# Graph attention: the dense score products use three PSUM banks and run three chunks ahead of the weight transposes

### Which function is being tuned?

```python
Xq = (H @ W_lin.T).reshape(bt, n, h, dh)
Xv = (H @ W_val.T).reshape(bt, n, h, dh)
e = jnp.einsum('behd,hd->beh', leaky_relu(Xq[:, src] + Xq[:, dst], 0.2), a)
e = e + jnp.log(A0[src, dst] + EPS)[None, :, None]
e_t = e.transpose(1, 0, 2)
m = jax.ops.segment_max(e_t, src, num_segments=n)
ex = jnp.exp(e_t - m[src])
denom = jax.ops.segment_sum(ex, src, num_segments=n)
attn = ex / denom[src]
Y = jax.ops.segment_sum(attn[..., None] * Xv[:, dst].transpose(1, 0, 2, 3), src, num_segments=n)
return Y.transpose(1, 0, 2, 3).reshape(bt, n, d) @ W_out.T
```

### What does the change do?

The dense products cycle through PSUM banks 0, 1 and 6 in place of 0 and 1, and PE runs `dense(0)` to `dense(2)` first, then `dense(k+3)` ahead of `turn_weights(k)`. The counts that tell PE when a bank has been read are shifted by one.

```diff
+    def dense_bank(k):
+        return bank((0, 1, 6)[k % 3])
...
-                                mm = pe.matmul(bank(k % 2), part[j][:, e, :], pairs[:, e, k * 512:(k + 1) * 512],
+                                mm = pe.matmul(dense_bank(k), part[j][:, e, :], pairs[:, e, k * 512:(k + 1) * 512],
...
-                    dense(0)
-                    dense(1)
+                    for k in range(3):
+                        dense(k)
                     for k in range(CHUNKS):
-                        if k + 2 < CHUNKS:
-                            dense(k + 2)
+                        if k + 3 < CHUNKS:
+                            dense(k + 3)
                         turn_weights(k)
...
-                dve.sem_inc(dense_in, 2)
+                dve.sem_inc(dense_in, 3)
...
-                        tt(x, bank(k % 2).rearrange("p (n m) -> p n m", m=N),
+                        tt(x, dense_bank(k).rearrange("p (n m) -> p n m", m=N),
                            log_a[:, k * 512:(k + 1) * 512].rearrange("p (n m) -> p n m", m=N), ALU.add)\
                             .then_inc(dense_in, 1)
-                        dve.wait_ge(dense_in, v + 3)
+                        dve.wait_ge(dense_in, v + 4)
```

### What did one profiled run look like?

One profiled execution on the slowest core, in us unless ns is written; L12 is line 12 of the kernel. 1 busy time (PEld: TensorE's weight loads), 2 busy tenths in 40 slices (PEclk: granted clock), 3 DMA queues, 4 the chain that ended last, 5 costly groups with the idle time before them and its releaser, 6 DMA issues. The chain is left out here.

```text
span 3520.2 us, 42720 instructions
## 1 busy us (share of the span) xinstructions
PE 2619.1 (74%) x11746; PEld 1336.2 (38%) x11746; DVE 1724.9 (49%) x5598; ACT 973.6 (28%) x1654; POOL 346.8 (10%) x351
## 2 busy tenths in 40 slices
PE   3333300029798983978788779899999999999993
PEld 2222200016453442444444357544445555333332
DVE  5555588865452148656565632255443333223227
ACT  0000000002322231434343434465443343223221
POOL 0000000001004201010110101022110000000004
PEclk9999999999899985989998989999999999999995
DMA  4000000000112100000000000100000000000002
GB/s 137 0 0 0 0 0 0 0 0 0 31 40 85 60 0 33 1 1 1 1 1 1 1 1 0 36 0 12 0 0 24 0 0 9 4 0 0 0 0 95
DMA packets 19828, 50.56 MB, mean 14 GB/s; under 512 B 2928, under 2 KB 12016, under 8 KB 17200
## 3 DMA queue, kind: packets, MB, share of 16 engines
q1 hardware_dynamic: 17648, 41.21, 3.4%
q0 software_dynamic: 2112, 8.39, 0.7%
HBM read 34.91 MB, written 14.68 MB: 14 GB/s over the span
## 5 line engine op out<-in xcount | busy, mean ns | idle before, releaser
L1726 PE MATMUL ps<-T,wx 128*128 x2832 | 858.9, 467 | 9.1 <-DMA wx<-in_l_wx 9.1
L1771 ACT ACTIVATE gate<-ps,lstm_bias,lstm_scale 128x512 f32<-128x512 f32 (+1 forms) x504 | 362.2, 725 | 678.0 <-PE ps L1737 552.2
L1726 PEld LDWEIGHTS ps<-T,wx 128*128 128x128 f16 (+1 forms) x2832 | 323.2, 114 | 531.2 <-issue 323.5
L1737 PE MATMUL ps<-state,wh 128*128 128x512 f16 (+1 forms) x1728 | 322.7, 347 | 0.0
L1805 DVE TENSOR_TENSOR gate<-gate 128x512 f32<-128x512 f32 (+1 forms) x72 | 44.0, 611 | 492.8 <-ACT gate L1771 484.7
L1737 PEld LDWEIGHTS ps<-state,wh 128*128 128x128 f16 x1728 | 169.3, 98 | 154.9 <-issue 7.6
L1022 PE MATMUL ps<-T,l_w 128*128 (+1 forms) x512 | 224.9, 592 | 1.0 <-DVE l_hstat L1120 1.0
L1836 POOL COPY T<-state 128x512 f16 (+1 forms) x144 | 117.7, 891 | 1094.7 <-DVE state L1820 1094.7
L253 PE MATMUL ps<-tab,big 64*64 64x64 f32 x12 | 2.7, 323 | 248.0 <-DVE big L480 248.0
L1818 DVE SCALAR_TENSOR_TENSOR gate<-gate 128x512 f32<-128x512 f32 (+1 forms) x144 | 95.3, 662 | 144.7 <-ACT gate L1781 144.7
L1022 PEld LDWEIGHTS ps<-T,l_w 128*128 128x128 f32 x512 | 96.1, 190 | 116.6 <-issue 107.1
(11 more groups left out here) (416 smaller groups left out, 3952.0 us busy)
## 6 DMA issues: line engine op xcount, KB each, us to landing
X<-in_x POOLq DMA_DIRECT2D x4, 2048.0 KB, 22.0
out<-X SPq DMA_DIRECT2D x8, 1024.0 KB, 8.1
split_raw<-in_l_split SPq DMA_DIRECT2D x16, 384.0 KB, 3.1
split_raw<-in_l_split SPq DMA_DIRECT2D x6, 1024.0 KB, 5.0
split<-split_halves SPq DMA_DIRECT2D x6, 1024.0 KB, 3.8
wx<-split SPq DMA_DIRECT2D x3, 1024.0 KB, 5.0
wh<-split SPq DMA_DIRECT2D x3, 1024.0 KB, 4.9
log_a<-in_adj_row SPq DMA_DIRECT2D x1, 2048.0 KB, 8.8
```

The source lines that it names most:

```text
L1726: mm = pe.matmul(bank, weight, x, start=k == 0 and a + b == 0, stop=t == 0 and k == 1 and (p == 1 or a == 1))
L1737: mm = pe.matmul(gate_bank(c, q), w_h[:, a, k, col:col + P], state[last][:, b, k, 0:C], start=False, stop=k == 1 and a == 1)
L1771: ins = nc.scalar.activation(gate[c][q][:, 0:C], ps[:, (c * 4 + q) * 512:(c * 4 + q) * 512 + C], ACT.Tanh if q == 2 else ACT.Sigmoid, bias ...
```

### What were the times without the change?

| | before |
|---|---|
| median of 3 runs | 3524.3 us (3522.83 to 3525.03) |
| the profiled execution | 3522.36 us, its span 3520.2 us |
| mean granted TensorE clock, share of full speed | 0.951 |
| PE busy | 2619.1 us, 74% |
| DVE busy | 1724.9 us, 49% |
| ACT busy | 973.6 us, 28% |
| POOL busy | 346.8 us, 10% |
| the softmax stage of the last block, first dense product to first weighted sum | 1980.42 to 2021.90 us |

### Did it help?

The kernel needs nearly the same time, 0.38% less.

| | before | after |
|---|---|---|
| median of 6 runs | 3523.49 us (3522.83 to 3525.03) | 3510.48 us (3509.48 to 3511.30) |
| ratio, with 95% interval | | 0.9962 (0.9951 to 0.9972) |
| the profiled execution, its span | 3522.36 us, 3520.2 us | 3510.69 us, 3508.7 us |
| attention layer, softmax stages of the 4 blocks, summed | 166.5 us | 153.6 us |
| its weighted sums and output products, summed | 141.4 us | 140.7 us |

The kernel is 13.0 us faster, by medians. The lower three lines are read from the starts of TensorE's weight loads in the two traces; a softmax stage runs from the load of its first dense product to that of the first weighted sum. They say where the time went: 12.9 us left the softmax stages, 3.2 us from each block.

The account below looks back on a forecast made before the run. VectorE was taken to set the softmax stage's pace; 3.82 us of waits less 0.86 us returned gives 2.96 us a block, 11.8 us in all, from 3524.3 to 3512.5 us, range 3508.5 to 3517.0 us.

Parts of the forecast that it names:

- VectorE sets the pace of the softmax stage: Softmax stage: about 3.44 us of VectorE's own work a chunk, plus three waits a block of 1.28, 1.27 and 1.27 us.
- The bank has been read long before: Softmax stage, dense product moved ahead of the transposes: its PSUM bank is already read, so it need not wait for it.
- A product and the transposes fit into VectorE's time for a chunk: Softmax stage on TensorE: product of 2.75 us and transposes of 0.63 us fit in 3.44 us, so all three waits go.
- The gain is 3.82 us a block: Softmax stage: the three VectorE waits for dense products disappear, 3.82 us a block, 15.3 us in four blocks.
- 0.86 us come back: Block end: exponential of chunk 7 ends after 4.30 us, VectorE arrives after about 3.44 us and waits some 0.86 us.
- the case that the forecast had named as a risk: Last transposes of a block: TensorE's clock falls in longer idle time, each costs a few tenths more, gain nearer 10 us.
- The way to the other side: Softmax stage: half-clock products of 5.5 us delay transposes, about 2 us a chunk over five chunks, some 3564 us; slower: 0.04.

### Why was the prediction right?

The change made the kernel 13.0 us faster, 3523.49 to 3510.48 us; the forecast was 3512.5 us, 11.8 us less than the 3524.3 us then known, within 3508.5 to 3517.0 us. The main cause is the place of the dense product in TensorE's order, and not the third PSUM bank: with the new order and only two banks the kernel took 3511.08 us, with three banks and the old order 3523.98 us. The product no longer stands behind transposes that wait for VectorE's previous chunk, and VectorE's idle time ahead of its adds fell from 37.8 to 22.8 us.

1. *VectorE sets the pace of the softmax stage and idles 1.27 us, three times a block, for a dense product that TensorE takes up too late.* Right. In the kernel before, its adds waited 37.8 us, in the one after 22.8 us, and all twelve waits at chunks 3, 5 and 7 were gone. The waits came from a loop. These rows of the last block before the change are VectorE's last step of chunk 2, GpSimd's product and the transposes of chunk 2, and the dense product of chunk 5:

```profile
1999.46 0.20 DVE L1585 RECIPROCAL den<-den 128x8 f32<-128x8 f32 x1
...
1999.84 1.04 POOL L1255 TENSOR_TENSOR leaky<-leaky,den 128x512 f32<-128x512 f32 x1 [3.74 <-DVE den L1585]
...
2000.98 0.63 PE L1364 MATMUL ps<-eye,leaky 128*128 128x128 f32 x4 [1.56 <-issue]
...
2001.45 2.75 PE L1353 MATMUL ps<-pairs,part 128*128 128x512 bf16 x12
```

The add of chunk 5 follows at 2004.31 us. From VectorE's end of chunk 2, at 1999.66 us, to this add are 4.65 us, against some 3.4 us of VectorE's own work in that time. Two runs show the loop. With half of GpSimd's product left out, so that it is 0.43 us shorter, the waits in the kernel before shrank by 0.44 us, to 0.83 us. And with the three banks and the new order kept, but each product held until GpSimd had finished the earlier chunk, the kernel took 3523.05 us; the add then waited for the transposes behind that product, which free its buffer. That only every second chunk waited fits the same numbers: a wait of 1.27 us gives TensorE that much lead for the next chunk.

2. *The bank has been read long before.* Right, and more than was said: it holds for two banks as well. In the last block of the kernel with the new order and two banks, the add of chunk 3 had read its bank by 1987.20 us, and the product of chunk 5, which writes this bank again, started at 1988.42 us. The program's order alone does not ensure that; the times do. The add of chunk 3 comes on VectorE right behind the sums of chunk 1 and took 0.65 us, while the product of chunk 5 stands on TensorE behind the transposes of chunk 1, which first wait 1.04 us for GpSimd.

3. *A product and the transposes fit into VectorE's time for a chunk.* Right at three chunks ahead. With four chunks ahead, the product of chunk 4 stood before the first transposes as the fifth in a row; the add of chunk 3 then waited 1.38 us for the buffer that these transposes free, and the kernel took 3519.09 us.

4. *The gain is 3.82 us a block, and 0.86 us come back where the sums of chunk 7 wait for their exponential: 2.96 us.* The mechanism was right, both sizes were a little off, in opposite ways. In the last block the adds of chunks 2 to 7 span 16.94 us in place of 21.05 us, so the waits cost 4.11 us and not 3.82 us: an add that does not wait also starts before the instruction ahead of it has quite ended (at 1999.58 us, where that one ended at 1999.66 us). The wait for the exponential is 1.47 us and not 0.86 us. Of the 0.61 us more, some 0.45 us are the clock: the transposes of chunk 5 ran at half of it (1.09 us for 0.63 us), the case that the forecast had named as a risk, and with TensorE's idle time at the end of the stage filled with products these transposes took 0.63 us and the wait fell to 1.03 us a block. The forecast left out the other 0.15 us or so: the 0.10 us from the end of the exponential to the sums, and VectorE's time, 3.38 us in place of 3.44 us. But from the add of chunk 7 to the end of VectorE's last chunk the block lost only 1.07 us, because the sums of chunk 7, which came right behind those of chunk 6 before, took 1.57 us then and 1.12 us now; behind that 0.26 us were gained in the last copies, and ahead of the first add 0.19 us lost. The sum, -4.11 + 1.07 - 0.26 + 0.19 = -3.11 us, is the measured one within 0.01 us: 41.46 to 38.36 us. All four blocks give 12.9 us.

5. *The way to the other side, products at half clock holding up the transposes.* It did not happen: in the last block the granted clock was 1.00 from 1977 us, when the first product was done, to 1998 us, when the last one was. The clock fell after that, at the end of the stage, where it cost the 0.45 us of point 4.

What stays open: 1.3 to 1.5 us over four blocks that come and go in the stages behind, where the clock returns at a slightly different moment (the edge scores of four blocks took 342.9 us before and after the change, but 344.2 to 344.4 us in three of the experiments). Time gained only at the end of a block, 0.6 to 0.7 us, did not show up in the total of two kernels, the one with half of GpSimd's product and the one with an earlier exponential. The edge scores took back 1.3 of the 2.8 us and 1.5 of the 2.3 us that these two gained over four blocks; the rest is smaller than the 3.5 us by which the start of the layer's first dense product differs between the traces. Why the clock's return shifts that way was not settled.

### What carries over to other kernels?

On an engine that works through its instructions in order, place what feeds the slowest engine ahead of what waits for that engine, and first look for the loop: add up one turn of it from the rows, and compare with the slow engine's own time per turn. Ask next whether a buffer is waited for at all; here the extra bank did nothing, and one more chunk of lead cost 8.6 us, 5.5 us of it in waits for a buffer, because the transposes that free it now stand behind one product more. And look at what TensorE does in waits of a few microseconds: products into an unused bank in two such places brought 3510.48 us down to 3486.80 us: 23.7 us, where the change itself gave 13.0 us.

### What did the runs show of the hardware?

TensorE's clock stood at two levels. In the last block of the changed kernel it idled 3.9 us ahead of the first dense product, and the 7 us from 1970 us on, with the end of that idle time and the product, were granted 0.51 of the full clock; with nine products in the idle time, so that 1.85 us of it were left, the clock stayed at 1.00. Nine products of 512 columns took 2.10 us there; with 0.38 us for one of them, that is (2.10 - 0.38) / 8 = 0.215 us from one to the next. At half clock the weight loads of the first product of a block in the kernel before started 0.427 us apart. The Trainium skill, "TensorE: Matmul & The Clock Gate", section "Wait — 56ns, not 53.3ns?", gives 215.7 and 426.7 ns for 512 columns at 2.4 and 1.2 GHz; the trace agrees.

The length of an idle stretch did not decide alone. In the changed kernel the transposes of chunk 5 came after 2.76 us of idle time and ran at a clock of 0.50 (1.09 us); with filling ahead of the first product they came after 2.76 us as well, and ran at 1.00 (0.63 us).

The same page of the Trainium skill, section "A second HAM failure mode: psum-queue depth-cycling", tells of a kernel that went through PSUM banks in turn, idled for short times between the groups of products, and saw its clock fall and rise again. In this one it did not come to that: with three banks in turn, the clock was 1.00 while products and transposes alternated, from 1977 to 1990 us:

```profile
1977.00:1990.00 13.00, 12.88 (x64) 6.24 (x64) 11.87 (x26) 4.68 (x11) 2.08 (x2) 1.00 0.00 0
```
